# Tokens split 1112 and 936 over a pair of cores, one more rotation of the weight buffers, and products of two units interleaved where their operands are still being made

## The chip, the cores and the metric

The kernel runs on one Trainium2 chip with 8 cores. Four batch rows are each given to a pair of cores. The time is that of the slowest of the eight cores, in microseconds (us) on the device. PE is the matmul engine (PEld its weight loads), DVE the vector engine, ACT the scalar engine, POOL and SP the two engines whose queues issue the transfers here.

## What is computed

A sequential layer: RMS norm, five square projections, a gated linear scan over time, an output projection, a layer norm, a quantised feed-forward part and a second layer norm.

```python
B, T, D, S, I = 4, 2048, 2048, 2048, 8192
xn = x * rsqrt(mean(x**2)) * rms_w
f  = sigmoid(xn @ Wf.T + bf)
z  = (xn @ Wz.T) * sigmoid(xn @ Wzg.T)
h_t = f_t * h_(t-1) + z_t                       # scan over the 2048 tokens of a row
y  = (silu(xn @ Wga.T) * (xn @ Wgb.T) * h) @ Wout.T + bout + x
x1 = layernorm(x + y)
g, u = x1 @ dq(gate).T, x1 @ dq(up).T           # dq(w) = (w - 128) * scale, 8192 rows
x2 = layernorm(x1 + (silu(g) * u) @ dq(down).T)
```

## The kernel before

**Cores.** The even core of a pair (role a, `R.second` false) owns the first `T0` = 1120 tokens of its batch row, the odd one (role b) the last `T1` = 928. The scan runs through time, so role b first works out f, zg and z for the first 1120 tokens as well, only to get the state at the border. `T_`, `H` and `w` of a unit are its tokens, half of them, and the columns of one matmul: role a splits a half into two blocks of `n` = 280 columns, role b takes its 464 in one. Role b's work on the first tokens goes in columns of 280 too.

**Units.** The work is a list of units. A unit is one 256x2048 slice of a weight matrix pair against all of the core's tokens, done by a 2x2 block scheme with seven products (`M5, M2, M3, M4, M1, M6, M7`) instead of eight: `product(u, pos)` is 8 steps k of the contraction, on sums of weight quarters (`wsum`, built by DVE in `weight_sums`) or on plain quarters (`raw`), and sums of the operand's quarters (`xo`, `go`, `fo`, `ho`). Kinds are `f, zg, z, ga, gb` (projections, p = 0 to 7), `o` (output projection, p = 0 to 7), `g, u` (gate and up, 32 of each) and `d` (down). Where operand sums don't exist yet, plain units of 64 matmuls (one block of tokens, no sums) stand in: the first six units, and eight units at the start of the feed-forward part (`block_unit`, `plain_unit`): g, u for p = 0 and 1 on token block 0, then on block 1. In the text u8 is the first seven-product unit behind those eight, o0 to o7 are the output projection's units, and gb7 is the last projection unit ahead of o0.

**Order.** Each engine's program is written out by hand and waits on counting semaphores. PE: within a unit M5, M2, M3, M4, M1, M6, M7. M6 and M7 write where M3 and M4 did, so they wait until ACT or DVE has emptied those banks (`s_c`); a unit's M5 waits for both additions into `t` of the unit before (`s_d`). DVE starts unit u with the weight sums of u+1 and does everything else of u behind them. ACT converts uint8 weights into bf16 (`convert(i)` for the i-th unit of the feed-forward part), empties banks, applies the gates and takes squares for the norms.

**Weight buffers.** Three `raw` buffers of 8 KB a partition in turns. POOL's queue loads those of the projections and of `o`; a load waits until the unit that used the buffer last is through on PE:

```python
before = R.load_before(l)
if before is not None:
    g.wait_ge(s_mm, R.mm[R.loads[before][1] + 1])
```

From the feed-forward part on the third buffer holds two uint8 buffers (`wu8`), which SP's queue fills; `convert(i)` writes `raw[i % 2]`.

**Norms.** Sums over channels are made on PE with a matrix of ones (`stat_group`), DVE works out mean and root (`rms_finish`, `norm_finish`), PE spreads the rows (`select`), ACT copies them to `mb` and `rb`. `norm_pair(b, k)` on DVE then makes block b of the normalised operand for step k (four instructions), and `norm_sums` the sums.

**The first units.** Units 0 to 2 are f, zg, z on token block 0, units 3 to 5 the same on block 1; the squares of block 1 (ACT) and their sums (PE) run during units 2 and 3. Unit 6 is the first of seven products; its M3 and M4 wait for `first_sums` step by step.

## Time and profile before

| | us |
|---|---|
| median of 3 runs | 2107.39 |
| the runs | 2090.51, 2107.39, 2108.73 |
| profiled execution | 2090.87 |
| its span on the slowest core (core 2, role a) | 2089.1 |
| spans of role a (cores 0, 2, 4, 6) | 2087.3, 2089.1, 2087.3, 2088.7 |
| spans of role b (cores 1, 3, 5, 7) | 2067.6, 2066.4, 2066.0, 2069.0 |

The span runs from a core's first to its last instruction; the execution's own time holds 1.8 us around it. The table's last two rows are to be read together: the time is that of the four role a cores. On the slowest core PE is busy 96% of the span, DVE 63%, ACT 40%, POOL 6%.

### The profile page before, as it was taken

To read this page: it belongs to the slowest core of one execution; us is meant where nothing else is said; L and a number is where in the kernel's file an instruction comes from. 1 tells how busy PE (TensorE), PEld (TensorE's weight loads), DVE (VectorE), ACT (ScalarE), POOL (GpSimd) and SP (SyncE) were. 2 spreads that over 40 slices of the span, in tenths; PEclk is the share of its full clock that TensorE was granted. 3 is DMA by queue.
4 is the path that set the end of the run, shared out by engine and by line. 5 is a ranking of instruction groups with operands and counts; after the bars stand their busy time and mean duration, and the time that the engine had idled before them with its cause. 6 is when DMAs were issued, how large, how long until landed. Compare 5 with 4: busy or idle time off the path is not lost.

```text
span 2089.1 us, 42494 instructions; the slowest of 8 cores (2066.0 to 2089.1 us)
## 1 busy us (share of the span) xinstructions
PE 2002.5 (96%) x16844; PEld 1622.1 (78%) x16844; DVE 1309.8 (63%) x2054; ACT 828.0 (40%) x757; POOL 133.4 (6%) x176
## 2 busy tenths in 40 slices
PE   5799999999999889999999999999999999999994
PEld 3578888888878667888888888888888888888883
DVE  3867666766666596666446666556666555666763
ACT  3322222222224345444454444334444334444443
POOL 1000000000000000000000000220000220000120
PEclk9999999999999979999999999999999999999997
DMA  9434444444366223111341111551111552110434
GB/s 148 70 61 82 81 82 82 81 75 77 72 109 112 51 78 122 42 42 63 130 151 42 42 38 38 215 210 49 42 41 42 194 185 97 42 36 26 162 121 178
DMA packets 38089, 188.56 MB, mean 90 GB/s; under 512 B 5312, under 2 KB 5312, under 8 KB 25600
## 3 DMA queue, kind: packets, MB, share of 16 engines
q0 software_dynamic: 18368, 119.15, 23.8%
q1 hardware_dynamic: 19520, 66.60, 9.8%
q8 instruction: 142, 2.33, 0.5%
q14 instruction: 59, 0.48, 0.1%
HBM read 203.96 MB, written 41.29 MB: 117 GB/s over the span
## 4 chain that ended last, share of the span: by engine, by line
PE 91%; DVE 4%; DMA 2%; issue 1%; ACT 1%; POOL 0%; DVEq 0%; ACTq 0%; POOLq 0%
PE ps L738 86%; PE ps L686 2%; PE ps L600 2%; DMA xs<-x_first 1%; DMA raw<-wo 1%; DVE to_a L1572 0%; DVE wsum L1102 0%; PE ps L573 0%; DVE xo_first L1170 0%; DVE yln_a L1301 0%; DVE tt L1297 0%; DVE tt L1298 0%; DVE xo_first L1166 0%; PE ps L760 0%; PE ps L645 0%
## 5 line engine op out<-in xcount | busy, mean ns | idle before, releaser
L738 PE MATMUL ps<-fo_a,wsum 128*128 128x280 bf16 x4800 | 582.5, 283 | 1.8 <-DVE ho_a L1270 1.8
L738 PEld LDWEIGHTS ps<-fo_a,wsum 128*128 128x128 bf16 x4800 | 469.6, 98 | 104.4 <-issue 2.1
L932 ACT ACTIVATE raw<-wu,off 128x4096 bf16<-128x4096 uint8 x100 | 370.3, 3704 | 172.5 <-PE ps L738 157.8
L1102 DVE TENSOR_TENSOR wsum<-raw 128x1024 bf16<-128x1024 bf16 x685 | 423.0, 682 | 20.0 <-ACT raw L932 11.4
L738 PE MATMUL ps<-xo_first,wsum 128*128 128x280 bf16 x2960 | 361.7, 284 | 6.3 <-DVE og L1388 4.5
L738 PEld LDWEIGHTS ps<-xo_first,wsum 128*128 128x128 bf16 x2960 | 290.2, 98 | 71.6 <-issue 7.3
L738 PE MATMUL ps<-ho_a,wsum 128*128 128x280 bf16 x2560 | 311.0, 283 | 0.0
L738 PEld LDWEIGHTS ps<-ho_a,wsum 128*128 128x128 bf16 x2560 | 249.9, 98 | 55.4 <-issue 1.1
L1049 ACT ACTIVATE t<-ps 128x560 f32<-128x560 f32 x137 | 87.3, 638 | 468.1 <-PE ps L738 455.5
L1431 DVE TENSOR_TENSOR t<-ps,t 128x560 f32<-128x560 f32 x137 | 101.6, 741 | 230.9 <-PE ps L738 230.1
L738 PE MATMUL ps<-fo_a,raw 128*128 128x280 bf16 x1920 | 238.6, 283 | 0.0
L738 PEld LDWEIGHTS ps<-fo_a,raw 128*128 128x128 bf16 x1920 | 187.9, 98 | 40.9
L738 PE MATMUL ps<-xo_first,raw 128*128 128x280 bf16 x1184 | 151.3, 286 | 9.3 <-DVE xo_first L1170 9.3
L1461 DVE TENSOR_TENSOR ev<-ps,t 128x560 f32<-128x560 f32 x105 | 77.8, 741 | 127.8 <-PE ps L738 127.7
L1051 ACT ACTIVATE t<-ps 128x560 f32<-128x560 f32 x137 | 87.3, 637 | 164.6 <-PE ps L738 164.6
L738 PEld LDWEIGHTS ps<-xo_first,raw 128*128 128x128 bf16 x1184 | 116.1, 99 | 38.6 <-issue 12.6
L1370 DVE TENSOR_TENSOR t<-t,t 128x560 f32<-128x560 f32 x137 | 101.0, 737 | 63.0 <-ACT t L1051 62.7
L738 PE MATMUL ps<-ho_a,raw 128*128 128x280 bf16 x1024 | 127.3, 283 | 0.0
L738 PEld LDWEIGHTS ps<-ho_a,raw 128*128 128x128 bf16 x1024 | 100.2, 98 | 21.8
L1480 DVE TENSOR_TENSOR ev<-ps,t 128x560 f32<-128x560 f32 x105 | 77.8, 741 | 54.3 <-PE ps L738 50.2
L567 POOL TENSOR_TENSOR ev<-t,yb 128x560 f32<-128x560 f32 x24 | 32.7, 1362 | 763.5 <-DVE t L1431 763.5
L738 PE MATMUL ps<-go_a,wsum 128*128 128x280 bf16 x640 | 77.8, 283 | 0.0
(184 smaller groups left out, 1454.2 us busy)
## 6 DMA issues: line engine op xcount, KB each, us to landing
y_acc<-yb POOLq DMA_DIRECT2D x24, 1120.0 KB, 4.4
yb<-y_acc POOLq DMA_DIRECT2D x24, 1120.0 KB, 5.7
wu<-wg SPq DMA_DIRECT2D x34, 512.0 KB, 3.6
wu<-wu SPq DMA_DIRECT2D x34, 512.0 KB, 3.6
wu<-wdn SPq DMA_DIRECT2D x32, 512.0 KB, 3.5
raw<-wf POOLq DMA_DIRECT2D x8, 1024.0 KB, 9.1
raw<-wzg POOLq DMA_DIRECT2D x8, 1024.0 KB, 9.4
raw<-wz POOLq DMA_DIRECT2D x8, 1024.0 KB, 9.2
```

The costliest lines, as they stand in the source:

```text
L567: g.tensor_tensor(ev[:, 0, 0:R.H], t5[:, R.so[u] % 2, 0:R.H], yb[slot][:, 3, 0:R.H], ALU.add).then_inc(s_dp, 1)
L600: return t.matmul(ps[:, R.bank(u, q), 0:NMAX], raw[R.raw_slot(u)][:, 2 * r + c, k, :], xs[:, R.block[u], k, c, h, :], start=(k == 0 and c ...
L686: return t.matmul(ps[:, R.bank(u, q), 0:w], raw[slot][:, 2 * r + c, k, :], quarter_operand(R, u, c, h, k), start=(k == 0 and c == 0), stop ...
L738: ins = t.matmul(ps[:, 2 * slot + b, 0:w], lhs, op[:, k, b * w:(b + 1) * w], start=(pos in (M5, M2, M1) and k == 0), stop=(k == 7), skip_g ...
L932: a.activation(raw[i % 2][:].rearrange("p a b c -> p (a b c)"), wu8[i % 2][:].rearrange("p a b c -> p (a b c)"), AF.Identity, bias=off[:, ...
L1049: a.activation(cut(u, t5[:, R.so[u] % 2, 0:H]), psv(u, x), AF.Copy).then_inc(s_t, 1)
L1051: a.activation(cut(u, t2[:, R.so[u] % 2, 0:H]), psv(u, y), AF.Copy).then_inc(s_t, 1)
L1102: v.tensor_tensor(W[:, i], A[:, one], A[:, two], op).then_inc(s_ws, 1)
L1370: v.tensor_tensor(tu, tu, t2[:, R.so[u] % 2, 0:H], ALU.add).then_inc(s_d, 1)
L1431: v.tensor_tensor(cut(u, tu), psv(u, z), cut(u, tu), ALU.subtract).then_inc(s_d, 1)
L1461: v.tensor_tensor(cut(u, ev0), psv(u, x), cut(u, tu), ALU.add).then_inc(s_e, 1)
L1480: v.tensor_tensor(cut(u, ev1), psv(u, y), cut(u, tu), ALU.add).then_inc(s_e, 1)
```

## The change

- **Split.** `T0, T1` are 1112 and 936. Matmuls are 278 columns wide where they were 280, and 468 (blocks: 234) where they were 464 (232). Buffers keep the addresses that 1120 gave them (`TA`, `HA`, `NA`), so rows inside them are 1112 bytes apart where they were 1120, and role b's 936 where they were 928.
- **First units.** The eight groups of sums of block 1 all stand in unit 2, one after each 8 matmuls, where they began at the third such place and ended in unit 3; the selection of block 1's root stands inside unit 3 ahead of step 5, where it stood behind the unit. DVE scales two more steps ahead of `first_out(3)`. In unit 6 M3, M4 and M1 are interleaved step by step (`first_products`), and M6 comes behind.
- **Output projection.** `raw_slot_of_load` turns the three buffers one place further at o0. Squares are taken in four pieces, each as soon as its half row is made.
- **Start of the feed-forward part.** `convert(0)` moves into o7; ACT converts two units further ahead, and units 2, 3, 6 and 7 of the part are converted into the `wsum` buffers, which plain units don't use. The unit g and the unit u of p = 0 are interleaved on PE, u two steps behind g, on 8 banks instead of 6. The spread rows come in the order in which block 0 needs them, and `norm_pair` starts two copies earlier. Four of block 1's pairs move behind unit 2, two more behind the second u unit.

```diff
-T0, T1 = 1120, 928
+T0, T1 = 1112, 936
+TA = 1120
+HA, NA = TA // 2, TA // 4
...
     def raw_slot_of_load(self, l):
-        return l % 3 if l < self.l_ffn else (l - self.l_ffn) % 2
+        if l < self.l_out:
+            return l % 3
+        if l < self.l_ffn:
+            return (l + 1) % 3
+        i = l - self.l_ffn
+        if i in (2, 3, 6, 7):
+            return 3 + i % 2
+        return 1 - i % 2
...
-        return (self.ring[u] + q) % 6
+        return (self.ring[u] + q) % (8 if u >= self.u_ffn else 6)
...
+    def weights(R, u):
+
+        slot = R.raw_slot(u)
+        if slot < 3:
+            return raw[slot]
+        return wsum[(R.so[R.u_ffn + 8] + slot - 3) % 2][:, 0:4]
...
-                        if b == 1 and k in (2, 4):
-                            first_stat(1, 5 + k // 2)
+                        if b == 1 and k == 5:
+                            first_select(1)
...
-                            if kind == "z" and b == 0 and k in (3, 7) and 2 * q + k // 4 >= 2:
-                                first_stat(1, 2 * q + k // 4 - 2)
+                            if kind == "z" and b == 0 and k in (3, 7):
+                                first_stat(1, 2 * q + k // 4)
...
+                if p == 0 and kind == "g":
...
                     for k in range(8):
                         t.wait_ge(s_xo, base + 2 * k + 2)
-                        for q in range(4):
-                            for c in range(2):
-                                ins = step(q, k, c)
-                            if k == 7:
-                                ins.then_inc(s_mm, 1)
-                else:
+                        all_steps(u, k)
+                        if k == 2:
+                            t.wait_ge(s_cv, u - R.u_ffn + 2)
+                            for q in range(4):
+                                bank_free(u + 1, R.bank(u + 1, q))
+                        if k >= 2:
+                            all_steps(u + 1, k - 2)
+                    for k in range(6, 8):
+                        all_steps(u + 1, k)
...
+            def first_products(u):
+
+                for b in range(2):
+                    bank_free(u, 2 * R.slots(u)[2] + b)
+                for k in range(8):
+                    t.wait_ge(s_xo, XO_NORM + 3 * (k + 1))
+                    for pos, slot, lhs in ((M3, R.slots(u)[0], raw[R.raw_slot(u)][:, RAW_OF[M3], k, :]),
+                                           (M4, R.slots(u)[1], raw[R.raw_slot(u)][:, RAW_OF[M4], k, :]),
+                                           (M1, R.slots(u)[2], wsum[R.so[u] % 2][:, SUM_OF[M1], k, :])):
...
-                for c in range(4):
+                for c in (0, 2, 1, 3):
                     select(t, stt[0][:, 0:R.n], c, R.n, c)
...
+                    for j, h, done, n in ((0, 1, s_c, R.two[u] + 1), (1, 0, s_c, R.two[u] + 2),
+                                          (1, 1, s_y, 2 * p + 1), (0, 0, s_y, 2 * p + 2)):
+                        a.wait_ge(done, n)
+                        a.activation(half(sq[j], h, R.H), half(R.yln[:, p + 8 * j], h, R.H), AF.Square).then_inc(s_sq, 1)
...
                 if u == R.u_ffn:
                     squares(u - 1)
                     norm_copies(2)
-                    convert(0)
                     convert(1)
+                    convert(2)
+                    convert(3)
...
+                            convert(0)
...
+            v.wait_ge(s_bc, 4)
+            for k in range(2):
+                first_scale(1, k)
             first_out(3)
-            for k in range(3):
+            for k in range(2, 4):
                 first_scale(1, k)
...
-                    for k in range(4):
+                    v.wait_ge(s_bc, bc_counts(R)[2])
+                    for k in range(2):
                         norm_pair(1, k)
                 elif kind == "u":
+                    if b == 0 and p == 1:
+                        for k in range(2, 6):
+                            norm_pair(1, k)
                     for q in range(4):
                         plain_out(u, q)
-                    if b == 0 and p == 0:
-                        for k in range(4, 8):
+                    if b == 0 and p == 1:
+                        for k in range(6, 8):
                             norm_pair(1, k)
-                    elif b == 0:
                         norm_sums()
...
-                    v.wait_ge(s_bc, bc_counts(R)[2])
+                    v.wait_ge(s_bc, bc_counts(R)[2] - 2)
```

POOL's queue at the output projection, before. `raw_43`, `raw_44` and `raw_45` are the three weight buffers, `xr` the input rows for the residual; the projections' last three loads, z7, ga7 and gb7, went into raw_44, raw_45 and raw_43.

```order
L484 DMA raw_44<-wo 128x4096
L484 DMA raw_45<-wo 128x4096
L484 DMA raw_43<-wo 128x4096
L484 DMA raw_44<-wo 128x4096
L514 DMA xr_62<-x_own 128x2240
L484 DMA raw_45<-wo 128x4096
```

And now:

```order
L501 DMA raw_45<-wo 128x4096
L501 DMA raw_43<-wo 128x4096
L501 DMA raw_44<-wo 128x4096
L501 DMA raw_45<-wo 128x4096
L531 DMA xr_62<-x_own 128x2224
L501 DMA raw_43<-wo 128x4096
```

The load of o0 now takes the buffer of ga7 and that of o1 the buffer of gb7; each waits for the unit two ahead of its own where it waited for the one three ahead. From o3 on it is three again.

ACT from the last squares on, before (`wu_0`, `wu_1` are the uint8 buffers; the two rows ahead of the first `mb` belong to the norm).

```order
L1061 ACTIVATE warm<-ones 128x1
L967 ACTIVATE sq_64<-yln_a 128x1120
L967 ACTIVATE sq_65<-yln_a 128x1120
L939 ACTIVATE stt_91<-stt_90 128x280
L943 ACTIVATE mb<-ps 128x280 x4
L946 ACTIVATE rb<-ps 128x280 x4
L932 ACTIVATE raw_43<-wu_0_46,off 128x4096
L932 ACTIVATE raw_44<-wu_1_47,off 128x4096
L921 ACTIVATE sg<-ps,gsc 128x280 x4
```

And now:

```order
L1116 ACTIVATE warm<-ones 128x1
L986 ACTIVATE raw_44<-wu_0_46,off 128x4096
L1018 ACTIVATE sq_64<-yln_a 128x556
L1018 ACTIVATE sq_65<-yln_a 128x556 x2
L1018 ACTIVATE sq_64<-yln_a 128x556
L993 ACTIVATE stt_91<-stt_90 128x278
L997 ACTIVATE mb<-ps 128x278 x4
L1000 ACTIVATE rb<-ps 128x278 x4
L986 ACTIVATE raw_43<-wu_1_47,off 128x4096
L986 ACTIVATE wsum_49<-wu_0_46,off 128x4096
L986 ACTIVATE wsum_48<-wu_1_47,off 128x4096
L972 ACTIVATE sg<-ps,gsc 128x278 x4
```

The first conversion stands ahead of the last squares, and three stand between the copies and the first gate where two did.

PE in unit 6, before: M5 and M2, then M3 and M4, then M1, M6 and M7.

```order
L738 MATMUL ps<-xo_first,wsum_48 128x280 x32
L738 MATMUL ps<-xo_first,raw_43 128x280 x32
L738 MATMUL ps<-xo_first,wsum_48 128x280 x48
L738 MATMUL ps<-xo_first,wsum_49 128x280 x32
L738 MATMUL ps<-xo_first,raw_44 128x280 x32
```

And now the end of it:

```order
L777 MATMUL ps<-xo_first,raw_43 128x278 x4
L777 MATMUL ps<-xo_first,wsum_48 128x278 x2
L762 MATMUL ps<-xo_first,wsum_48 128x278 x32
L762 MATMUL ps<-xo_first,wsum_49 128x278 x32
L762 MATMUL ps<-xo_first,raw_44 128x278 x32
```

Only M6 and M7 stand behind the last step of the operand sums, where M4, M1, M6 and M7 did.

## Rows read from the trace of the kernel before

**Rows 1.** Spans and granted TensorE clock of the slowest core of each role.

```profile
core 2: 2089.1 us, clock 0.978
...
core 7: 2069.0 us, clock 0.979
```

**Rows 2.** Stretches of core 2, then core 3: PE, PEld, DVE, ACT, POOL busy, clock, DMA.

```profile
1100.00:1300.00 200.00, 200.00 (x1680) 164.21 (x1679) 128.93 (x207) 94.68 (x73) 0.00 (x0) 1.00 0.13 41
...
1300.00:1500.00 200.00, 200.00 (x1022) 99.89 (x1021) 134.90 (x231) 101.52 (x75) 27.00 (x28) 1.00 0.33 110
```

**Rows 3.** What PE of core 3 waited for, 900 to 1040 us: total, times, longest.

```profile
PE ps L686 <- DVE yln_b L1301: 4.9, 6, 1.4
PE ps L686 <- ACT raw L932: 4.3, 1, 4.3
PE ps L645 <- ACT sq L967: 3.3, 2, 2.8
```

**Rows 4.** Product matmuls, line 738: core 2, core 3, core 3's on `xo_first`.

```profile
0.00:2089.10 2089.10, 1838.36 (x15344) 1501.03 (x15344) 0.98 0.34 90
...
0.00:2066.40 2066.40, 1832.51 (x10192) 996.83 (x10192) 0.98 0.42 100
...
0.00:2066.40 2066.40, 290.37 (x2352) 0.98 0.42 100
```

**Rows 5.** DVE of core 2 from gb7 to o0: start, length, instruction, idle before.

```profile
592.46 3.10 DVE L1102 TENSOR_TENSOR wsum<-raw 128x1024 bf16<-128x1024 bf16 x5 [8.60 <-DMA raw<-wo]
...
607.45 3.09 DVE L1102 TENSOR_TENSOR wsum<-raw 128x1024 bf16<-128x1024 bf16 x5
...
611.11 0.79 DVE L1399 SCALAR_TENSOR_TENSOR yln_a<-ps,obv,xr 128x560 bf16<-128x560 f32 x1
```

**Rows 6.** PE of core 2, M6 and M7 of gb7.

```profile
597.01 6.09 PE L738 MATMUL ps<-xo_first,wsum 128*128 128x280 bf16 x32 [4.46 <-DVE og L1388]
```

**Rows 7.** Eight loads of `wo`, core 2 and core 3: issue to landing.

```profile
DMA to landing us min/median/max: 8.2/8.8/14.2
...
DMA to landing us min/median/max: 8.3/8.5/13.0
```

**Rows 8.** PE of core 3, last products of gb7, and of o0.

```profile
836.22 4.98 PE L738 MATMUL ps<-xo_b,wsum 128*128 128x464 bf16 x16 [5.44 <-DVE og L1388]
...
849.78 6.43 PE L738 MATMUL ps<-go_b,wsum 128*128 128x464 bf16 x32 [0.76 <-DVE yln_b L1399]
```

**Rows 9.** DVE of core 3, weight sums of o1.

```profile
845.28 3.09 DVE L1102 TENSOR_TENSOR wsum<-raw 128x1024 bf16<-128x1024 bf16 x5
```

**Rows 10.** Core 3 while 16 matmuls ran behind a wait, columns as in 2.

```profile
836.20:841.00 4.80, 4.78 (x16) 2.04 (x17) 3.01 (x6) 0.00 (x0) 0.00 (x0) 0.64 0.00 0
```

**Rows 11.** PE of core 3: last products of o7, first of u8.

```profile
929.29 4.87 PE L738 MATMUL ps<-go_b,wsum 128*128 128x464 bf16 x24
...
1016.51 4.98 PE L738 MATMUL ps<-fo_b,wsum 128*128 128x464 bf16 x16 [2.85 <-DVE ho_b L1270]
```

**Rows 12.** DVE of core 3 in the plain units of the feed-forward part.

```profile
947.17 0.64 DVE L1297 TENSOR_TENSOR tt<-yln_b,mb 128x464 f32<-128x464 bf16 x1 [3.01 <-ACT rb L946]
...
949.58 0.63 DVE L1297 TENSOR_TENSOR tt<-yln_b,mb 128x464 f32<-128x464 bf16 x1
...
987.04 1.55 DVE L1270 SCALAR_TENSOR_TENSOR ho_b<-ps,usc,sg 128x232 bf16<-128x232 f32 x4
...
999.83 1.70 DVE L1270 SCALAR_TENSOR_TENSOR ho_b<-ps,usc,sg 128x232 bf16<-128x232 f32 x4
```

**Rows 13.** DVE of core 2 behind `first_sums`.

```profile
105.74 4.86 DVE L1279 TENSOR_TENSOR_SCAN hscan<-fgate,zval 128x1120 bf16<-128x1120 bf16 x2
...
114.35 0.74 DVE L1431 TENSOR_TENSOR t<-ps,t 128x560 f32<-128x560 f32 x1
```

**Rows 14.** PE of core 2, last step of M3 and all of M4, unit 6.

```profile
105.97 4.19 PE L738 MATMUL ps<-xo_first,raw 128*128 128x280 bf16 x18 [1.04 <-DVE xo_first L1170]
```

**Rows 15.** ACT of core 3, unit 6: emptying the banks of M3 and M4.

```profile
106.84 1.35 ACT L998 ACTIVATE fgate<-ps,fbv 128x560 bf16<-128x560 f32 x2 [16.87 <-DVE hscan L1279]
```

More of the change, by code:

```diff
@@ L336, in build_program @@
         R.yfin = at(o_go, "yfin_" + R.name, [128, KD, R.T], BF16)
-        o_late = o_go + 2 * KD * TMAX
-        R.sq2 = [at(o_late + 2 * TMAX * j, f"sqf{j}_" + R.name, [128, R.T], BF16) for j in range(2)]
-        R.xres = [at(o_late + 4 * TMAX + 8 * HMAX * j, f"xres{j}_" + R.name, [128, 4, HMAX], BF16)
+        o_late = o_go + 2 * KD * TA
+        R.sq2 = [at(o_late + 2 * TA * j, f"sqf{j}_" + R.name, [128, R.T], BF16) for j in range(2)]
+        R.xres = [at(o_late + 4 * TA + 8 * HA * j, f"xres{j}_" + R.name, [128, 4, HMAX], BF16)
                   for j in range(2)]
@@ L405, in sq_counts @@
         own = first + (16 if R.second else 0)
-        return first, own, own + 16, own + 32
+        return first, own, own + 32, own + 48
     XO_NORM, XO_FIRST, XO_LN = 32, 56, 56
@@ L628, in tensor_first @@
                 else:
-                    if kind == "zg":
-                        first_select(b)
+                    if kind == "zg" and b == 0:
+                        first_select(0)
                     for q in range(4):
@@ L677, in plain_unit, with step, all_steps @@
                 T_, H, nb, w = R.dims(u)
-                slot = R.raw_slot(u)
-                making = p == 0 and kind == "g"
                 base = xo_base(R)[1] + 16 * b
-                t.wait_ge(s_cv, u - R.u_ffn + 1)
                 order = ((0, 0), (1, 0), (0, 1), (1, 1))
-                def step(q, k, c):
+                def step(u, q, k, c):
                     r, h = order[q]
-                    return t.matmul(ps[:, R.bank(u, q), 0:w], raw[slot][:, 2 * r + c, k, :],
+                    return t.matmul(ps[:, R.bank(u, q), 0:w], weights(R, u)[:, 2 * r + c, k, :],
                                     quarter_operand(R, u, c, h, k),
                                     start=(k == 0 and c == 0), stop=(k == 7 and c == 1))
-                if making:
+                def all_steps(u, k):
+                    for q in range(4):
+                        for c in range(2):
+                            ins = step(u, q, k, c)
+                        if k == 7:
+                            ins.then_inc(s_mm, 1)
+                if p == 0 and kind == "g":
+                    t.wait_ge(s_cv, u - R.u_ffn + 1)
                     for q in range(4):
@@ L704, in plain_unit @@
                             for c in range(2):
-                                ins = step(q, k, c)
+                                ins = step(u, q, k, c)
                         ins.then_inc(s_mm, 1)
@@ L741, in product @@
                 ins.then_inc(s_mm, 1)
+            def first_products(u):
[6 more added lines that the diff above has]
+                                           (M1, R.slots(u)[2], wsum[R.so[u] % 2][:, SUM_OF[M1], k, :])):
+                        for b in range(2):
+                            ins = t.matmul(ps[:, 2 * slot + b, 0:NMAX], lhs, operand(R, u, pos)[:, k, b * NMAX:(b + 1) * NMAX],
+                                           start=(pos == M1 and k == 0), stop=(k == 7), skip_group_check=(pos != M1))
+                        if k == 7:
+                            ins.then_inc(s_mm, 1)
             def stat_pair(u, src_of, total):
@@ L830, in tensor_program @@
                 product(u, M2)
+                if u == N_FIRST_UNITS:
+                    t.wait_ge(s_t, R.two[u] + 2)
+                    t.wait_ge(s_ws, R.ws[u] + 3)
+                    first_products(u)
+                    t.wait_ge(s_ws, R.ws[u] + 4)
+                    t.wait_ge(s_c, R.two[u] + 1)
+                    product(u, M6)
+                    t.wait_ge(s_ws, R.ws[u] + 5)
+                    t.wait_ge(s_c, R.two[u] + 2)
+                    product(u, M7)
+                    own_stats(u)
+                    continue
                 t.wait_ge(s_t, R.two[u] + 1)
@@ L927, in convert @@
                 u = R.u_ffn + i
-                before = R.loads[R.load_before(R.load_of[u])][1]
                 a.wait_ge(s_u8[i % 2], 16 * (i // 2 + 1))
-                a.wait_ge(s_mm, R.mm[before] + 4)
-                a.wait_ge(s_ws, R.ws[before + 1])
-                a.activation(raw[i % 2][:].rearrange("p a b c -> p (a b c)"),
+                if i in (2, 3):
+                    a.wait_ge(s_mm, R.mm[R.u_ffn - 3 + i])
+                else:
+                    before = R.loads[R.load_before(R.load_of[u])][1]
+                    a.wait_ge(s_mm, R.mm[before] + 4)
+                    a.wait_ge(s_ws, R.ws[before + 1])
+                a.activation(weights(R, u)[:].rearrange("p a b c -> p (a b c)"),
                              wu8[i % 2][:].rearrange("p a b c -> p (a b c)"),
@@ L1188, in vector_first @@
             v.wait_ge(s_const, N_CONST)
+            v.wait_ge(s_bc, 4)
+            for k in range(2):
+                first_scale(1, k)
             first_out(3)
-            for k in range(3):
+            for k in range(2, 4):
                 first_scale(1, k)
             first_out(4)
-            for k in range(3, 5):
+            for k in range(4, 5):
                 first_scale(1, k)
```

72 lines of the change are left out of this document (36 added, 36 removed).

## The prediction

> **What bounds the kernel now.** I read the spans of all cores first, then stretches of 200 us, then what PE waited for, then the order of time around the three places that the change rewrites. The spans say that there are two kernels in one: the role a cores end last, core 2 at 2089.1 us, and the slowest role b core, core 7, at 2069.0 [rows 1]. In the middle stretches PE is busy for all of its 200 us at a granted clock of 1.00, with DVE and ACT well below [rows 2]. So away from a few places PE's matmul stream alone sets the time, and a core's span is its columns plus its gaps. The gaps lie at the start (up to some 110 us), between projections and output projection, and around the first layer norm. For core 3 the list of waits from 900 to 1040 us shows the last of these: 4.9 us for DVE's norm pairs, 4.3 for a weight conversion, 3.3 for squares [rows 3]. The time of the kernel is the larger of two sums, one for each role; I work out both.
>
> **Widths.** Core 2 issues 1680 matmuls of 280 columns in 200 us, 119.0 ns each; core 3 issues 1022 of 464 columns in 200 us, 195.7 ns each [rows 2]. The difference of 76.7 ns over 184 columns is 0.417 ns a column. Role a has 15344 product matmuls [rows 4], each two columns narrower: 15344 x 2 x 0.417 = 12.8 us less, and some 900 matmuls of the plain units bring it to 13.6. Role b has 10192, of which 2352 are on the first tokens in 280 columns [rows 4]. The other 7840 grow by four columns, 7840 x 4 x 0.417 = 13.1 us more, the 2352 shrink by two, 2.0 us less; with the plain units (wider by two in the feed-forward part, narrower by two at the start) it is 11.2 us more. All of this is on the path, since PE is the path. The split alone would put core 2 at 2075.5 and core 7 at 2080.2: **the role that ends last changes**, and from here on role b's terms decide.
>
> The row shows 0.417 ns a column. The Trainium skill (TensorE: Matmul & The Clock Gate, section Back-to-back issue gap) states for streams of weight load and matmul pairs 81 ns at 128 columns and 131 ns at 512, which is 0.13 ns a column; an estimate from that page makes the widths worth a third of the above for either role. The two rows speak against it: such pairs are what both cores run, and they lie at 119.0 and 195.7 ns.
>
> **Output projection: a new wait.** This is the price that the change's words don't hold. The buffers turn one place further at o0, so o1's weights go where gb7's are and can't be asked for until PE is through with gb7. On core 2 that is at 597.01 + 6.09 = 603.1 us [rows 6]. A load of `wo` lands 8.2 us after its issue at best and 8.8 in the median [rows 7], so at 611.6. DVE starts the weight sums of o1 at 607.45 before [rows 5] and has everything else of o0 behind them in its queue: it would start at 611.6, 4.1 us later, and what then empties the bank for M6 (L1399, at 611.11 before) as much later. PE gets to M6 at about 612.5, so it stands for 3.7 us where it stood for none. Core 3 the same: gb7 ends at 836.22 + 4.98 = 841.2 [rows 8], the load lands at 849.7, the sums started at 845.28 [rows 9], so all is 4.4 us later; the 0.76 us that PE waits there before [rows 8] becomes 5.1, which is 4.3 more. A restart costs on top: behind its wait of 5.44 us core 3 took 4.98 us for 16 matmuls that take 16 x 0.1957 = 3.1 at full clock, and the granted clock of that stretch is 0.64, a mix of the two levels 1.2 and 2.4 GHz [rows 8, 10]; that is 1.9 us. Sum: **6.2 us more** on role b, 5.7 on role a. Bounds: 3.5 (nothing for the clock, landing at the minimum) to 7.5. The load of o0 moves too, behind the end of ga7, but the two `xr` loads ahead of it keep the transfer engines busy until about then, and it landed 14.2 us after its issue [rows 7]: nothing for it, at most 1. The DMAs behind o1's load on POOL's queue are o2's and o3's, which have a unit to spare.
>
> **Layer norm and plain units.** I walk through core 3. o7 ends at 929.29 + 4.87 = 934.2, u8 starts at 1016.51 [rows 11]: 82.3 us for 512 matmuls that PE could do in 50.6. What changes:
> - Three of the four squares are ready ahead of the last half row, so the sums end sooner by a half row's square, of the 3.3 us [rows 3] an estimated 0.9. DVE's pairs need two of the eight copies less, an estimated 1.3 us. They start at 947.17 before [rows 12], now at 945.0.
> - The first conversion is done in o7, so PE no longer waits 4.3 us for it [rows 3] and starts behind the first pair, 2.4 us (949.58 - 947.17) later: 947.4.
> - The eight pairs of block 0 end at 964.3. PE now has g and u to do at each, 16 matmuls or 1.6 us for 2.4 us of DVE, and 32 are left behind the last: two units are done at 967.5. Six more at 64 x 98.9 ns each end at 1005.5.
> - Does DVE keep up? 16 pairs 38.6, four gates of 1.55 each 6.2, the sums 999.83 - (987.04 + 1.5) = 11.3 [rows 12], weight sums 3.1: 59.2 us from 945.0, so 1004.2, and it has to wait twice on the way. It is as long as PE's path; u8 starts at about 1006.2.
>
> That is 10.3 us less, and u8's first 16 matmuls need not restart cold, which cost 1.9 there (4.98 us, [rows 11]): **12.1 us less**. Role a's stage has the same form, and I take 12 for it. Bounds: 7 if the clock stays low while PE is paced by DVE (PE would need 3.1 us a step then) or a gate comes late; 14 if DVE's waits vanish.
>
> **First units.** Unit 6 interleaved hides M4 and M1, 3.8 us at full clock, in the waits for `first_sums`. But behind those sums DVE has two scans and the weight sums of unit 7 to do, and ends its addition for unit 6 at 114.35 + 0.74 = 115.1 us [rows 13], on which unit 7 waits; before, PE is through with M4 at 110.2 [rows 14] and with M1, M6 and M7 (48 matmuls, 5.7 us) at 115.9. So at most 0.8 us can be won: the 3.8 us **turn into a wait** for DVE. On core 3 it is worse: M6 needs a bank that ACT empties from 106.84 on, because it waits for the scan [rows 15]; PE would be through with its interleaved steps some 3 to 4 us ahead of that, and restart slowly. The sums of block 1, moved ahead, stand before their squares exist (ACT loads a table first) and hold PE by 1 to 3 us, which the earlier root gives back. I take 0 for role a and +1 for role b, between -1.5 (all of DVE's chain shifts up) and +3 (two restarts of 1.9).
>
> **The sums.** Role a: 2089.1 - 13.6 + 5.7 - 12 + 0 = 2069.2. Role b: 2069.0 + 11.2 + 6.2 - 12.1 + 1 = 2075.3. So an odd core ends last, at 2075.3, and the execution, with 1.8 us around it, takes 2077.1 against its own 2090.87, a ratio of 0.9934. The three runs shown lie at 2090.5, 2107.4 and 2108.7, so the profiled one sits at the low level and the median 16.5 us above it; nothing in the diff chooses between the levels. The changed kernel should show the same pair, about 2077 and 2093.6; I name the middle, **2085 us**, and let the range hold both.
>
> **Rivals.**
> 1. *The wait at o1 doesn't come* (the change doesn't do that to the buffers' turn, or the load is quick): role b is 6 us better, 2071 on the profile's level. For it: the DMA engines are idle there. Against: the shortest of eight loads took 8.2 us. 0.15.
> 2. *The norm stage gives less* because DVE, not PE, ends it: role b at about 2083. For it: 59.2 us of DVE work in 61; each gate or copy that comes late lengthens it. 0.2.
> 3. *A third of the slope.* If near these widths the weight loads set the pitch more than the columns do, a third of the width terms is left: -4.5 on role a, +3.7 on role b. Role a then ends last, at 2078.3, time 2080. Against: core 2 and core 3 lie on 0.417 ns a column. 0.03. The page of the Trainium skill named above would have it so.
> 4. *Slower.* Operand rows are now 1112 and 936 bytes apart, no multiple of 16, where all were. If a matmul's read of such rows costs d ns more, role b with its 11088 matmuls loses 11.1 x d us and role a 16.2 x d: from d = 1.2 ns on the kernel is slower than before. At 2 ns it would be 2104. No row shows such a read; the pitches of 280 and 464 columns fit one straight line, which excludes nothing here. 0.05.
>
> The forecast itself, 2074 to 2080 on the profile's level, gets 0.5; the rest is spread.
>
> **The chances.** A measurement of this kernel tells about 1% from no change: its own three runs differ by 0.9%. The forecast is 0.66% faster, so it counts as faster in some 0.45 of its cases, rival 1 in 0.6, rival 2 in 0.25. Together: faster by over 1% 0.41, within 1% 0.5, slower 0.09. The range reaches from the best sum at the low level, 2069 (all bounds of role b at their good end), to the poor one at the high level, 2101.
>
> **What would show it.** Odd cores end last by 4 to 8 us, near 2075, even ones near 2069. Pitches 118.2 and 197.4 ns. PE waits 3 to 5 us in o0 for L1399's successor, with DVE's weight sums waiting for `wo` twice, not once. No wait for a conversion ahead of the plain units; u8 starts 60 to 75 us after the pairs begin, 10 us sooner than before. At unit 7 a wait for DVE of 1 to 4 us. The forecast fails if the even cores still end last, or if the norm stage's gain is off by more than 4 us.

## The result, and the profile after

The changed kernel takes 2111.3 us in the median of 20 runs, the kernel before, run beside it, 2091.2. The ratio is **1.007, with a 95% interval of 1.0041 to 1.0098**: slower, by a little under 1%. (The ratio compares only runs in the faster of the chip's two states, and since both kernels have some among these that lie 15 us above the lowest, it says more than a difference of two medians.) I had forecast a ratio of 0.9934.

The spans show it on both roles. Columns: span and mean granted clock.

```profile
core 0: 2103.3 us, clock 0.983
...
core 2: 2096.2 us, clock 0.984
core 3: 2092.5 us, clock 0.983
...
core 7: 2094.4 us, clock 0.980
```

Against [rows 1] core 2 lost 7 us where I expected a gain of 20 (cores 0, 4 and 6 lost 12 to 16), core 7 lost 25 where I expected a loss of 6. The even cores still end last. The stretches that answer to [rows 2], of core 0 and then of core 3, say where most of it went:

```profile
1100.00:1300.00 200.00, 200.00 (x1667) 162.16 (x1665) 126.89 (x204) 94.53 (x73) 0.00 (x0) 1.00 0.13 41
```

```profile
1100.00:1300.00 200.00, 200.00 (x1009) 97.57 (x1008) 122.07 (x208) 107.40 (x91) 7.17 (x10) 1.00 0.29 96
```

Nothing waits and the clock is 1.00, as before. But in the same 200 us core 0 does 1667 matmuls of 278 columns where it did 1680 of 280. **Each matmul became two columns narrower and 1 ns longer**: 120.0 ns, where 118.2 was expected. Role b has 198.1 ns where 197.4 was expected. (Such a count takes in a matmul at either edge of the 200 us, so it reads 0.1 to 0.4 ns low; the distances between starts, further down, don't.) Times the product matmuls of [rows 4] that is 15344 x 1.8 = 27.6 us on role a.

The rest of the change went nearly as worked out. At the output projection of core 3, PE and then DVE (start, length, instruction, idle before), to be read against [rows 8, 9]:

```profile
862.14 1.75 PE L762 MATMUL ps<-go_b,wsum 128*128 128x468 bf16 x8
869.66 7.97 PE L762 MATMUL ps<-go_b,wsum 128*128 128x468 bf16 x32 [5.77 <-DVE yln_b L1464]
```

```profile
859.45 0.40 DVE L1572 TENSOR_TENSOR go_b<-bt,go_b 128x468 bf16<-128x468 bf16 x1
865.14 3.10 DVE L1160 TENSOR_TENSOR wsum<-raw 128x1024 bf16<-128x1024 bf16 x5 [5.29 <-DMA raw<-wo]
868.16 0.63 DVE L1435 TENSOR_TENSOR t<-t,t 128x468 f32<-128x468 f32 x1
868.72 0.69 DVE L1464 SCALAR_TENSOR_TENSOR yln_b<-ps,obv,xr 128x468 bf16<-128x468 f32 x1
```

The reader sees the new wait as a chain: DVE stands 5.29 us for the load of o1's weights, has the sums and L1464 behind it, and PE stands 5.77 us for L1464, where it stood 0.76 us before. Its next 32 matmuls take 7.97 us, against 6.43 of [rows 8] for 32 of 464 columns. Core 0 shows the same with 4.16 us.

From o7's end to u8 core 3 now needs 72.8 us (956.6 to 1029.4), where it needed 82.3 [rows 11]. The same two stretches, before and after:

```profile
934.20:1016.50 82.30, 64.09 (x544) 56.62 (x545) 63.27 (x122) 47.89 (x38) 3.55 (x4) 0.85 0.36 117
```

```profile
956.60:1029.40 72.80, 60.97 (x545) 54.93 (x546) 63.40 (x120) 43.91 (x38) 3.54 (x4) 0.91 0.44 119
```

The work is the same (544 and 545 matmuls); PE waits less and the granted clock is 0.91 instead of 0.85. Among PE's waits on core 3 (total, times, longest) the one for the conversion [rows 3] is gone; the one for o1's chain (L1464) has grown from 0.8 us, and the one for ACT's bank in unit 6 (L1051) is new:

```profile
PE ps L762 <- DVE yln_b L1464: 5.8, 1, 5.8
...
PE ps L700 <- DVE yln_b L1362: 5.0, 6, 1.7
PE ps L762 <- ACT fgate L1051: 4.7, 1, 4.7
...
PE ps L590 <- DVE stt L1291: 3.6, 1, 3.6
```

So the question is one of 1.8 ns per matmul: what about 1112 and 936 bytes, or 278 and 468 columns, makes a matmul longer? A finer look gave the first hold. From the starts of PE's matmuls between 1100 and 1500 us I took the mean distance from each start to the next, by its place in the product (row k even or odd, block 0 or 1; some 800 matmuls in each place on core 0, 1000 on core 3):

```
                         k even,b0  k even,b1  k odd,b0  k odd,b1   mean (ns)
core 0, before  (280)      119.2      119.1      119.3     119.2    119.2
core 0, changed (278)      117.5      121.1      121.3     120.8    120.2
   start, mod 16 bytes       0         12          8         4
core 3, before  (464)      195.8        -        196.0       -      195.9
core 3, changed (468)      196.7        -        200.2       -      198.45
   start, mod 16 bytes       0          -          8         -
```

The matmuls whose row starts on a multiple of 16 bytes are quick, the others have 3.5 ns more. That is not yet what one of them costs, since the quick ones lie below the 118.2 that 278 columns should take: a distance moves time from one place to its neighbour, and only the mean is a price. It looks like my rival 4, and it is not, as the experiments show.

### The profile page after: what moved, and what is told of

The parts are those of the page before. It is cut to its first block, busy times and chain, and to the rows that moved or that the text cites. A ratio compares the mean times of both kernels' runs of the same rounds, so it can differ in the third digit from the quotient of the medians.

```text
span 2103.3 us, 42516 instructions; the slowest of 8 cores (2092.5 to 2103.3 us)
## 1 busy us (share of the span) xinstructions
PE 2013.8 (96%) x16844; PEld 1616.4 (77%) x16844; DVE 1305.6 (62%) x2054; ACT 826.7 (39%) x773; POOL 133.1 (6%) x176
## 4 chain that ended last, share of the span: by engine, by line
PE 90%; DVE 4%; DMA 3%; issue 1%; POOL 0%; ACT 0%; DVEq 0%; ACTq 0%; POOLq 0%
PE ps L762 87%; PE ps L700 2%; DMA xs<-x_first 2%; DMA raw<-wga 0%; DVE wsum L1160 0%; DMA raw<-wo 0%; PE ps L617 0%; DVE to_a L1637 0%; DVE yln_a L1362 0%; DVE xo_first L1228 0%; DVE tt L1359 0%; DVE tt L1358 0%; PE ps L662 0%; DVE xo_first L1224 0%; PE ps L825 0%
## 5 line engine op out<-in xcount | busy, mean ns | idle before, releaser
L762 PE MATMUL ps<-fo_a,wsum 128*128 128x278 bf16 x4800 | 587.2, 282 | 0.0
L762 PE MATMUL ps<-xo_first,wsum 128*128 128x278 bf16 x2944 | 363.1, 283 | 10.4 <-DVE og L1453 4.3
L762 PEld LDWEIGHTS ps<-xo_first,wsum 128*128 128x128 bf16 x2944 | 287.7, 98 | 79.9 <-issue 12.1
L762 PE MATMUL ps<-ho_a,wsum 128*128 128x278 bf16 x2560 | 313.5, 282 | 0.0
L1104 ACT ACTIVATE t<-ps 128x556 f32<-128x556 f32 x137 | 86.9, 634 | 491.3 <-PE ps L762 478.8
L1496 DVE TENSOR_TENSOR t<-ps,t 128x556 f32<-128x556 f32 x137 | 100.9, 737 | 236.5 <-PE ps L762 235.6
L762 PE MATMUL ps<-fo_a,raw 128*128 128x278 bf16 x1920 | 240.4, 282 | 0.0
L1526 DVE TENSOR_TENSOR ev<-ps,t 128x556 f32<-128x556 f32 x105 | 77.4, 737 | 130.3 <-PE ps L762 130.2
L1106 ACT ACTIVATE t<-ps 128x556 f32<-128x556 f32 x137 | 86.9, 634 | 167.5 <-PE ps L762 167.5
L762 PE MATMUL ps<-xo_first,raw 128*128 128x278 bf16 x1152 | 144.3, 282 | 0.0
L1435 DVE TENSOR_TENSOR t<-t,t 128x556 f32<-128x556 f32 x137 | 100.6, 734 | 66.0 <-ACT t L1106 66.0
L762 PE MATMUL ps<-ho_a,raw 128*128 128x278 bf16 x1024 | 128.2, 282 | 0.0
L1545 DVE TENSOR_TENSOR ev<-ps,t 128x556 f32<-128x556 f32 x105 | 77.3, 736 | 58.3 <-PE ps L762 53.3
```

The costliest lines, as they stand in the source:

```text
L762: ins = t.matmul(ps[:, 2 * slot + b, 0:w], lhs, op[:, k, b * w:(b + 1) * w], start=(pos in (M5, M2, M1) and k == 0), stop=(k == 7), skip_g ...
L1104: a.activation(cut(u, t5[:, R.so[u] % 2, 0:H]), psv(u, x), AF.Copy).then_inc(s_t, 1)
L1106: a.activation(cut(u, t2[:, R.so[u] % 2, 0:H]), psv(u, y), AF.Copy).then_inc(s_t, 1)
L1435: v.tensor_tensor(tu, tu, t2[:, R.so[u] % 2, 0:H], ALU.add).then_inc(s_d, 1)
L1496: v.tensor_tensor(cut(u, tu), psv(u, z), cut(u, tu), ALU.subtract).then_inc(s_d, 1)
L1526: v.tensor_tensor(cut(u, ev0), psv(u, x), cut(u, tu), ALU.add).then_inc(s_e, 1)
```

## The experiments

Theories at the start: **A**, a read that doesn't start on a multiple of 16 bytes costs; **B**, the width itself costs; **C**, the new order and its waits cost, not the pitch. First the change taken apart.

**s1_structure** and **s2_split**: the two halves of the change.

```diff
 # s1_structure: the changed kernel
-T0, T1 = 1112, 936
+T0, T1 = 1120, 928
 # s2_split: the kernel before
-T0, T1 = 1120, 928
+T0, T1 = 1112, 936
+TA = 1120        # places of the tiles go by TA, as in the changed kernel
```

> The changed kernel with 1120 and 928 tokens a core again; everything else of the change stays. If the operand rows or widths cost the time (theories A, start of rows, and B, the width itself), the pitches are 119.0 and 195.7 ns as before, and the structure's terms of the prediction hold: role a 2087 + 5.7 - 12 = 2081, role b 2067 + 6.2 - 12.1 + 1 = 2062, ratio 0.997. If the new waits cost it (theory C), it ends at 2095 or later, ratio 1.003 or more, though the pitches are the old ones.

> The kernel before with 1112 and 936 tokens a core (tiles at the places of before), nothing else changed. Theories A and B: role a's pitch 120.0 ns (1666 matmuls of 278 columns in 200 us) and role b's 198.1 ns (1010 of 468), as in the changed kernel; role a ends at 2087 + 16 = 2103 (15344 x 1.0 ns), role b at 2067 + 11 + 6 = 2084; ratio 1.0075. Theory C: pitches of 118.2 and 197.4 ns, role a at 2075, role b at 2079, ratio 0.995.

Measured: s1_structure has a ratio of 0.9978 (0.9968 to 0.9987), s2_split 1.0056 (1.0043 to 1.007). The split alone brings the long matmuls (1666 in 200 us on core 0, 1010 on core 3), without them the structure gains a little. Theory C is out as the cause of the loss. The pitches of the two on core 0, s1_structure first:

```profile
1100.00:1300.00 200.00, 200.00 (x1681) 164.23 (x1679) 129.11 (x207) 94.60 (x74) 0.00 (x0) 1.00 0.13 41
```

```profile
1100.00:1300.00 200.00, 200.00 (x1666) 162.22 (x1665) 124.80 (x199) 94.57 (x73) 0.00 (x0) 1.00 0.12 39
```

**w1_width** and **w2_shift**: width and start, each by itself, in the kernel before.

```diff
+cut = 0 if pos in (M5, M2, M1) and k == 0 else 2 if nb == 2 else 4
 # w1_width
-ins = t.matmul(ps[:, 2 * slot + b, 0:w], lhs, op[:, k, b * w:(b + 1) * w],
+ins = t.matmul(ps[:, 2 * slot + b, 0:w - cut], lhs, op[:, k, b * w:(b + 1) * w - cut],
 # w2_shift
+ins = t.matmul(ps[:, 2 * slot + b, 0:w - cut], lhs, op[:, k, b * w + cut:(b + 1) * w],
```

> The kernel before, rows and blocks where they are (1120 and 928 bytes a row), but all product matmuls except the first of a group leave out the last 2 of 280 columns (role a) and the last 4 of 464 (role b); those columns are wrong. Theory A (where a row starts decides): pitches fall with the columns, to 118.2 ns on role a (x1692 in 200 us) and to 194.1 on role b (x1030). Theory B (the width itself, no multiple of 8 or 16 any more, decides): role a at 120 ns or more (x1666), role b above 195 (x1025 or less).

> As w1_width, but it leaves out the first 2 of 280 columns and the first 4 of 464, so each read starts 4 bytes (role a) or 8 bytes (role b) behind a multiple of 16; widths are those of w1_width. Theory A: role a rises to 120 to 121 ns (x1653 to 1667), role b, with every read shifted by 8 where the changed kernel has one of two, by 1.4 ns over w1_width to 195.5 (x1023). Theory B: the same pitches as w1_width.

Measured, core 0 of w1_width and of w2_shift:

```profile
1100.00:1300.00 200.00, 200.00 (x1692) 165.31 (x1690) 129.37 (x209) 94.82 (x73) 2.70 (x2) 1.00 0.13 43
```

```profile
1100.00:1300.00 200.00, 200.00 (x1691) 165.32 (x1690) 129.59 (x208) 94.82 (x73) 2.54 (x2) 1.00 0.13 41
```

1692 and 1691, which is 118.2 ns for 278 columns (118.3 between starts), just what the slope of the prediction says, and it makes no difference that in w2_shift every read starts 4 bytes behind a multiple of 16. On core 3 it is 1030 and 1031 (194.1 ns). **Both A and B fall**, and rival 4's mechanism with A.

**w3_alternate**: perhaps a start doesn't cost, but a change of its place from one matmul to the next (theory T).

```diff
+lo = b * w + cut * ((b if nb == 2 else k) % 2)
+ins = t.matmul(ps[:, 2 * slot + b, 0:w - cut], lhs, op[:, k, lo:lo + w - cut],
```

> As w1_width and w2_shift, same widths (278 of 280, 460 of 464; the columns left out are wrong), but the columns left out change sides: role a reads block 0 from its start and block 1 from 4 bytes behind it, role b even rows from their start and odd rows from 8 bytes behind it, so the place of a start within 16 bytes changes from one matmul to the next as it does in the changed kernel. Theory T (the change of that place costs, not the place): role a 120 ns (x1666 in 200 us), role b 195.2 (x1025). Theories A and B, which neither w1_width nor w2_shift bore out: 118.3 and 194.2, as in both of them.

Measured, core 0:

```profile
1100.00:1300.00 200.00, 200.00 (x1692) 165.31 (x1690) 128.17 (x204) 94.71 (x73) 3.27 (x3) 1.00 0.14 46
```

1692, and 1030 on core 3 between 1300 and 1500 us, as with equal starts. T falls too. (By place core 3's distances run from 193.3 to 197.2 ns here, and yet their mean is 194.3, that of w1_width: once more a single distance is no price.) Three kernels have now read short and unaligned rows at full speed.

**p1_padded**: the changed kernel's widths, with the rows' distance of before.

```diff
-R.go = at(o_go, "go_" + R.name, [128, 7, 8, R.H], BF16)
+P = (R.H + 7) // 8 * 8        # 472 for role b; 560 for role a
+R.go = at(o_go, "go_" + R.name, [128, 7, 8, P], BF16)[:, :, :, 0:R.H]    # xo, fo, ho, yln alike
```

> The changed kernel with its operand rows 1120 bytes (role a) and 944 bytes (role b) apart again, 1112 and 936 of them used; block 1 of role a still starts 556 bytes into the row. Theory T: role b has equal starts and gets 197.4 ns (x1013), role a still changes between 0 and 12 within 16 bytes at each matmul and stays near 120 ns (x1666 to 1680). If the distance of the rows itself is what costs: role a 118.2 (x1692).

Measured, core 0 and core 3:

```profile
1100.00:1300.00 200.00, 200.00 (x1677) 162.26 (x1676) 125.63 (x200) 96.15 (x76) 0.00 (x0) 1.00 0.14 46
```

```profile
1100.00:1300.00 200.00, 200.00 (x1014) 99.12 (x1013) 123.36 (x210) 107.90 (x92) 7.16 (x10) 1.00 0.30 97
```

Role b is cured (1014 and, in the next 200 us, 1015: 197.1 ns; 197.5 between starts), role a half (119.2; block 0 to block 1 is 117.5 ns, block 1 to the next row 121.3). The numbers are those that T gives, but T was already out. What p1_padded takes away on role b, and on role a only between the rows, is something else: there a read no longer begins where the one before it ended. In the changed kernel row k ends at a byte that is 4, 8 or 12 behind a multiple of 16, and the next read starts at that byte, in the same 16 bytes: three of four reads on role a, one of two on role b. In the kernel before every read ends on a multiple of 16, so none does; nor does any in w1_width, w2_shift and w3_alternate, where columns are left out in between. This is **theory S**.

**p2_padded_blocks** also takes the meeting between blocks away, by running all rows of block 0 before block 1.

```diff
+steps = [(k, b) for k in range(8) for b in range(nb)]
+if not paced:        # no wait inside the product
+    steps.sort(key=lambda s: s[1])
+for k, b in steps:
```

> p1_padded, and where no wait paces the rows each product runs all eight rows of block 0 and then all eight of block 1, so that the place of the start changes twice in 16 matmuls. Theory T: role a 118.3 ns (x1690), role b 197.4 (x1013); role a ends 15344 x 1.8 = 28 us before the changed kernel's, role b 2352 x 1.8 + 7840 x 0.9 = 11 us before its; the slowest is then 17 to 20 us better than the changed kernel, ratio to the kernel before 0.997 to 1.0. Else: 120 ns on role a, ratio 1.006.

Measured, core 0:

```profile
1100.00:1300.00 200.00, 200.00 (x1688) 163.19 (x1686) 127.11 (x203) 95.37 (x74) 0.00 (x0) 1.00 0.13 43
```

1688 is 118.5 ns; core 3 has 1015, and the ratio is 0.9953 (0.9905 to 1.0). It fits S, and was expected by the dead T as well; so the next two were built to part S from all others.

**x1_reversed**: same tiles, same starts, same widths as the changed kernel, only the order within a product turned round, so that a read never starts where the last ended.

```diff
+if not paced:
+    steps.reverse()
```

> The changed kernel, its tiles and starts unchanged; only the order of the matmuls within a product is turned round where no wait paces the rows (row 7 first, block 1 before block 0). Theory S (new, from the per-matmul gaps of the changed kernel: it costs 2 ns when a matmul's read starts in the same 16 bytes in which the read of the matmul before it ended, which three of four reads do in role a and every second one in role b): no read meets the one before it, pitches 118.3 ns (x1690 in 200 us) and 197.5 (x1013), the slowest core 17 to 25 us better than in the changed kernel, ratio 0.995 to 0.999 to the kernel before. Theories A (place of the start) and T (its change), which have as many such starts and changes here: 120.0 and 198.1 ns, ratio 1.007.

Measured, core 0 and core 3:

```profile
1100.00:1300.00 200.00, 200.00 (x1688) 162.94 (x1687) 128.06 (x205) 94.62 (x73) 3.26 (x3) 1.00 0.14 46
```

```profile
1100.00:1300.00 200.00, 200.00 (x1014) 97.76 (x1013) 123.31 (x209) 108.04 (x92) 7.16 (x10) 1.00 0.29 97
```

118.5 and 197.1 ns (1015 in core 3's next 200 us); the ratio to the kernel before is 0.996 (0.9938 to 0.9983), 1.1% better than the changed kernel by nothing but the order of matmuls. Between starts core 0's mean falls from 120.2 to 118.6 ns and core 3's from 198.45 to 197.5. On core 0 one place in four is still long (k even, b1 has 121.6, the other three 117.5 to 117.6), though nothing meets there; that is the rest which the last paragraph of the next section leaves open.

**x2_shared** and **x4_shared16**: the converse, in the kernel before with its full widths: block 1 is read from 8 or 16 bytes before block 0's end.

```diff
+lo = b * w - (4 if b else 0)        # x4_shared16: 8
+ins = t.matmul(ps[:, 2 * slot + b, 0:w], lhs, op[:, k, lo:lo + w],
```

> The kernel before with its widths of 280 and 464 and its rows; block 1 of role a is read from 8 bytes before the end of block 0 (its last four columns come twice and the last four of the row are left out, wrong results). Theory S: one read of two starts in the 16 bytes in which the last one ended, 119.0 + 1.0 = 120.1 ns on role a (x1665), 195.7 unchanged on role b. Theories A and T were borne out by neither w2_shift nor w3_alternate and give 119.0 to 121.

> As x2_shared, but block 1 of role a is read from 16 bytes before the end of block 0: its start is a multiple of 16 and the 16 bytes it meets are read whole by both. Theory S in its plain form (the same 16 bytes twice in a row cost): 120.1 ns (x1665). If only a start within them costs: 119.0 (x1680).

Measured, core 0 of x2_shared and of x4_shared16:

```profile
1100.00:1300.00 200.00, 200.00 (x1667) 161.13 (x1665) 126.27 (x202) 94.50 (x73) 0.00 (x0) 1.00 0.13 41
```

```profile
1100.00:1300.00 200.00, 200.00 (x1667) 161.12 (x1666) 125.09 (x199) 94.18 (x72) 0.00 (x0) 1.00 0.13 41
```

1667 where the kernel before has 1680: one meeting in two reads, 120.0 ns instead of 119.0 (between starts 120.14 and 119.17), so 1.9 ns a meeting. It costs the same in x4_shared16, where every start is a multiple of 16. Core 3, whose rows are untouched, keeps 1023. Core 0 ends at 2099.1 and 2102.4 us (2087.3 before): this alone makes role a as slow as the changed kernel's. S is shown from both sides.

**s3_no_turn**: s1_structure with the buffers in their old turn at the output projection and the first conversion back behind the norm's copies.

```diff
-        if l < self.l_out:
-            return l % 3
         if l < self.l_ffn:
-            return (l + 1) % 3
+            return l % 3
 # ScalarE: convert(0) leaves o7 and stands behind norm_copies(2), ahead of convert(1)
```

> s1_structure (the change with 1120 and 928 tokens) without the turn of the weight buffers at the output projection, and so with the first conversion behind the copies of the norm again. By the prediction's terms the wait of 3.7 to 4.3 us and its cold restart in o0 go, 5.7 to 6.2 us; a wait for the conversion of about 4 us and the restart of 1.9 come back before the plain units: ratio to s1_structure between 0.998 and 1.001. If the turn costs more than its wait (rival), over 6 us better than s1_structure.

Measured: ratio 0.9896 (0.9805 to 0.9988), the even cores at 2077 to 2078.5 us, the odd ones at 2056 to 2060. PE's waits of core 3 between 830 and 1030 us (lines are 2 lower here), s1_structure first:

```profile
PE ps L700 <- DVE yln_b L1362: 6.7, 6, 2.6
PE ps L762 <- DVE yln_b L1464: 5.7, 1, 5.7
...
PE ps L590 <- DVE stt L1291: 2.3, 1, 2.3
```

```profile
PE ps L698 <- ACT raw L984: 4.3, 1, 4.3
PE ps L588 <- DVE stt L1289: 3.6, 1, 3.6
...
PE ps L698 <- DVE yln_b L1360: 1.7, 3, 0.7
...
PE ps L760 <- DVE yln_b L1462: 0.6, 1, 0.6
```

The wait of 5.7 us is gone. The wait for the conversion is back with its 4.3 us, but takes the place of 5.0 us of waiting for the norm's pairs: PE starts later and then finds more pairs ready. By stages, from the starts of the first and last matmul of each, in us; the last column is a stage that the edit leaves alone:

```
                        o0 to o7 end   o7 end to u8   u8 to last fo product
core 0, before             111.5           97.2          1121.0
core 0, s1_structure       120.0           85.4          1124.6
core 0, s3_no_turn         111.5           85.6          1121.0
core 4, before             111.5           97.2          1121.0
core 4, s1_structure       118.6           85.5          1121.0
core 4, s3_no_turn         111.5           84.9          1121.0
core 3, before              92.8           82.7           922.8
core 3, s1_structure       100.6           71.8           925.6
core 3, s3_no_turn          92.6           72.5           921.2
core 5, before              92.6           82.2           921.1
core 5, s1_structure        99.3           72.9           921.2
core 5, s3_no_turn          92.8           72.5           921.2
```

In s1_structure cores 0 and 3 lose time in the last column too, cores 4 and 5 don't; so I go by these. The turn costs 7.1 us on role a and 6.5 on role b, all of it in o0 (core 4: 20.4 us from o0's first matmul to o1's, where s3_no_turn has 13.4; the first column of cores 0 and 3 gives 8.5 and 8.0), and what it is for, the early conversion, is worth nothing that shows: between 0.6 us the wrong way (core 4) and 0.7 us (core 3). My expectation had it even, and its rival, over 6 us, was right; but not because the wait is dearer than its price in the prediction: the conversion gives nothing back.

**x3_reversed_no_turn**: x1_reversed with the edit of s3_no_turn.

> x1_reversed without the turn of the weight buffers at the output projection (as s3_no_turn): the changed split, no shared 16 bytes, no wait for o1's weights. Theory S: role a 2077 (s3_no_turn) - 13.6 = 2063, role b 2057 + 11.2 = 2068; ratio to the kernel before 0.990. Otherwise role a stays at 2092 or above, ratio 1.002.

Measured: median 2074.2 us, ratio 0.9917 (0.9884 to 0.9951), faster than both kernels. The spans are level now, which is what the split is good for:

```profile
core 0: 2070.8 us, clock 0.983
...
core 2: 2068.6 us, clock 0.986
core 3: 2071.8 us, clock 0.985
...
core 7: 2073.7 us, clock 0.984
```

The same column as above has 111.1 us on core 0 and 93.4 on core 3, where x1_reversed has 118.2 and 99.9: the turn's 7.1 and 6.5 us once more. Role a was expected at 2063 and lies at 2068.6 to 2072.5: its matmuls take 118.6 ns between starts and not 118.3 (15344 x 0.3 = 4.6 us). x3_reversed_no_turn can't be told from s3_no_turn by these intervals, which overlap; its slowest core in the profile is 4.8 us better (2073.7 against 2078.5).

## Why the prediction was wrong

The forecast was 0.66% faster, the kernel is 0.7% slower, and 2111.3 us lies outside the range, which ends at 2101. The step that failed is **Widths**: "each two columns narrower: 15344 x 2 x 0.417 = 12.8 us less". The narrower matmuls on role a took 1.0 ns more each, not 0.8 less, and so role a still ends last.

- **The slope was right, the term was not.** 0.417 ns a column holds at 278 and at 460 columns (w1_width, 118.2 and 194.1 ns), and at 468 where no reads meet (197.5 between starts in p1_padded and x1_reversed; the line gives 197.5 from 195.8 at 464). But the term took the pitch to depend on columns alone. With the rows of the new split three of four reads on role a meet the 16 bytes of the one before: 120.0 - 118.2 = 1.8 ns on 15344 matmuls, 27.6 us more. On role b it is 198.45 - 197.5 = 0.95 ns (both between starts) on 7840 and 1.8 on the 2352 of the first tokens: 7.4 + 4.2 = 11.6 us.
- **Rival 4 named the right place and the wrong mechanism.** It blamed the start of a row, with a point of decision of 1.2 ns; role a lost 1.8. That its size came out near is luck. "The pitches of 280 and 464 columns fit one straight line, which excludes nothing here" was true: both end on a multiple of 16 bytes, and two points always fit a line. Rows that give away their alignment are one of the few things that the split does, and no row of before bounded it; 0.05 was too little.
- **Rival 3**, a third of the slope (the estimate from the Trainium skill, TensorE: Matmul & The Clock Gate, section Back-to-back issue gap): from 280 columns (before) to 278 (w1_width) the pitch goes from 119.0 to 118.2 ns, from 464 to 460 it goes from 195.7 to 194.1, 0.4 ns a column. These runs decide against it.
- **The new wait at o1 came as told**, DVE's sums for the load, L1464 behind them, PE behind that. Size: PE waits 4.2 us on core 0 (3.7 expected), 5.8 on core 3 (5.1). The load took 9.1 and 9.2 us from gb7's last matmul to DVE's sums, not the 8.5 of the working. By s1_structure against s3_no_turn the whole costs 7.1 us on core 4 and 6.5 on core 5, where 5.7 and 6.2 were worked out: on core 4 4.1 are the wait and 3.0 the restart, which was put at some 2. Rival 1 is out.
- **Layer norm and plain units**: up to u8's start -11.8 us on core 0 (-12 was taken for role a's whole stage) and -10.9 on core 3 (10.3 worked out). Within u8 core 3 gains another 1.7 us (its first 56 matmuls take 12.65 us before and 10.97 in s1_structure), together 12.6 against 12.1; core 5 has no slow start of u8 before and gains 9.3 in all. In the changed kernel u8 of core 3 starts 72.8 us after o7's end where 72.0 was worked out. Its cause was misread in one point: the early conversion brings under 1 us, as s3_no_turn shows; the rest comes from the other edits of this stage together, which no run takes apart. Rival 2 is out.
- **First units**: the hidden M4 and M1 turned into waits, as worked out: 2.8 us for L1496 on core 0, 4.7 us for ACT's bank on core 3 (3 to 4 expected). From the first product to o0 core 0 takes 516.3 us before and 516.1 in s3_no_turn, core 3 758.5 and 758.8, against the 0 and +1 of the sum.
- **The sums again** with what was measured: role a 2069.2 + 27.6 + 1.4 + 0.2 = 2098.4 (the four even cores: 2096.2 to 2103.3), role b 2075.3 + 11.6 + 0.3 - 0.5 = 2086.7 (cores 3 and 7: 2092.5 and 2094.4). Part of what is left lies at the end, for which the prediction had no term. From the start of the last product matmul to the end of the span the even cores take 42.8 to 45.7 us before and 46.1 to 49.8 now, the odd ones 34.5 to 36.7 and 36.3 to 41.1; PE's part of it (22.9 to 24.1 us, and 19.5 to 20.9) hardly changes. That all cores now write their results at nearly the same time would fit: in x2_shared, where the roles end some 30 us apart, it is 44.1 to 44.2 and 33.8 to 33.9, in x3_reversed_no_turn, where they end together, 46.1 to 48.5 and 36.0 to 39.2. No run tests it by itself, so it is only argued. Some 4 to 5 us on cores 3 and 7 lie elsewhere; their first product starts 1.7 and 1.8 us later than before, but the odd cores' first products scatter by 2.5 us within the kernel before.

What stays open is a rest of some 0.3 ns on role a: between starts 118.6 ns in x1_reversed, 118.7 in p2_padded_blocks, 118.3 in w1_width. In the first two half of the reads touch 36 pieces of 16 bytes where w1_width's touch 35. In p2_padded_blocks these are the reads of block 1, whose distances have a mean of 119.2 against 118.1 for block 0, which would fit; but whether that is the cause wasn't tried.

## What to carry to other kernels

Where matmuls run back to back on rows that lie end to end, look at where each read ends and the next starts. If rows aren't a multiple of 16 bytes, pad them, or run the rows in an order in which neighbours don't follow each other; here the second cost nothing. And of a bundle of edits ask each one's worth alone: here the edits around the layer norm gained 9 to 13 us, the turn of the buffers lost 6.5 to 7.1 and gave nothing for it, the split lost what it should have gained because of the rows it made, and the whole was a loss.

## What the runs showed of the hardware

- A matmul whose moving read starts in the 16 bytes in which the read before it ended costs about 2 ns more, by the means between starts: 1.9 in x2_shared and x4_shared16 ((120.14 - 119.17) x 2), 1.9 on role b ((198.45 - 197.5) x 2, against p1_padded and x1_reversed), 2.1 on role a of the changed kernel against the same reads in turned order ((120.2 - 118.6) x 4 / 3). Against w1_width's 118.3 the last is 2.5, which takes in the rest that stays open. Block 1 of the kernel before starts at byte 560, in the same 32 bytes as block 0's end, at no cost (119.1 ns there, 119.2 elsewhere); and rows of 936 bytes meet in the middle of 16, at a multiple of 8, and cost. So of 8, 16 and 32 bytes the piece is 16.
- A read that starts 4 or 8 bytes behind a multiple of 16 costs nothing by itself (w2_shift, w3_alternate), nor does a width that isn't a multiple of 8 columns (w1_width).
- With no such read the pitch of these matmuls lies on one line: between starts 118.3, 119.2, 194.2, 195.8 and 197.5 ns at 278, 280, 460, 464 and 468 columns (w1_width, before, w1_width, before, x1_reversed), 0.417 ns a column and 2.5 ns on top.
- A wait of 5.4 us on PE (core 0 of s1_structure, in front of M6 in o0) was followed by 5 us with 26 matmuls at a granted clock of 0.57, a mix of the levels 1.2 and 2.4 GHz, where 45 run at 1.00: 19 x 0.119 = 2.3 us on top of the wait. On core 4 a wait of 4.1 us was followed by 5 us at 0.50 and 5 at 0.90, 3.0 us in all.

```profile
615.00:620.00 5.00, 0.12 (x1) 0.14 (x2) 4.84 (x8) 0.00 (x0) 0.00 (x0) 0.74 0.77 161
620.00:625.00 5.00, 5.00 (x26) 3.25 (x25) 1.79 (x4) 0.00 (x0) 0.00 (x0) 0.57 0.01 3
625.00:630.00 5.00, 5.00 (x45) 4.10 (x43) 4.53 (x7) 0.74 (x2) 1.06 (x2) 1.00 0.49 74
```
